# Routing loops written out, with rows scattered straight from the accumulator

**Profiler page.** One profiled execution on the slowest core, in us unless ns is written; L12 is line 12 of the kernel. 1 busy time (PEld: TensorE's weight loads), 2 busy tenths in 40 slices (PEclk: granted clock), 3 DMA queues, 4 the chain that ended last, 5 costly groups with the idle time before them and its releaser, 6 DMA issues.

```text
span 1099.5 us, 21587 instructions
## 1 busy us (share of the span) xinstructions
PE 849.9 (77%) x4994; PEld 600.5 (55%) x4995; DVE 746.5 (68%) x2073; ACT 528.0 (48%) x1549; POOL 609.4 (55%) x598
## 2 busy tenths in 40 slices
PE   1786576999999999999999998865533019999991
PEld 0572333676666666666666665542321018888881
DVE  3754898988988988998999897878482303433331
ACT  1053223676675776776776665653213103333330
POOL 2002775777777777777777777200036633555552
PEclk9896677999989999999999998995555559999996
DMA  6259443544545544545544444524006423656665
GB/s 165 67 136 248 144 120 104 142 137 136 141 125 141 141 127 138 141 130 139 142 129 141 138 126 127 163 64 138 0 30 215 143 94 60 97 92 98 96 97 140
DMA packets 84697, 136.10 MB, mean 124 GB/s; under 512 B 16719, under 2 KB 60106, under 8 KB 84539
## 3 DMA queue, kind: packets, MB, share of 16 engines
q0 software_dynamic: 32576, 79.13, 30.6%
q1 hardware_dynamic: 50667, 55.58, 17.0%
q10 hardware_dynamic: 1360, 0.27, 0.1%
HBM read 109.30 MB, written 35.24 MB: 131 GB/s over the span
## 4 chain that ended last, share of the span: by engine, by line
PE 40%; DMA 13%; DVE 11%; issue 9%; POOL 5%; ACT 2%; DVEq 1%; POOLq 0%; SPq 0%; ACTq 0%
PE banks L1000 14%; DMA result<-msg,work 10%; PE banks L947 10%; PE banks L958 4%; PE banks L935 4%; POOL ring L531 3%; DMA expert_rows<-work 3%; PE banks L1040 2%; DVE work L1306 2%; DVE msg L1316 2%; POOL result L569 1%; DVE fwd L1333 1%; PE banks L1035 1%; PE banks L981 1%; POOL expert_rows L546 1%
## 5 line engine op out<-in xcount | busy, mean ns | idle before, releaser
L531 POOL DMA_INDIRECT ring<-node_tab,src_col x440 | 452.4, 1028 | 165.5 <-issue 127.1
L1000 PE MATMUL banks<-msg,hot 128*128 128x264 f32 x880 | 253.8, 414 | 6.8 <-DVE msg L1316 5.6
L1306 DVE SCALAR_TENSOR_TENSOR work<-work,a_col,banks 128x256 f32<-128x256 f32 x440 | 190.6, 474 | 52.1 <-ACT work L646 32.7
L947 PE MATMUL banks<-hotT,big 128*128 128x256 bf16 x1320 | 196.9, 286 | 17.7 <-DVE big L1286 15.8
L1000 PEld LDWEIGHTS banks<-msg,hot 128*128 128x128 f32 x880 | 153.7, 195 | 49.8 <-DVE msg L1316 30.0
L947 PEld LDWEIGHTS banks<-hotT,big 128*128 x1320 | 133.0, 101 | 55.1 <-issue 29.2
L646 ACT ACTIVATE work<-banks 128x512 f32<-128x512 f32 x220 | 128.9, 587 | 62.5 <-DVE work L1306 31.3
L1316 DVE TENSOR_TENSOR msg<-ring,ex 128x528 f32<-128x528 f32 x220 | 153.3, 697 | 0.0
L659 ACT ACTIVATE xn<-iota_free,drel_col 128x128 f32<-128x128 f32 x440 | 150.0, 390 | 0.0
L569 POOL DMA_INDIRECT result<-msg,work x60 | 94.1, 1569 | 95.2 <-DMA result<-msg,work 65.3
L1079 PE MATMUL banks<-big,ring 128*128 128x256 f32 x488 | 117.0, 383 | 1.3 <-ACT big L810 1.3
(11 more groups left out here) (283 smaller groups left out, 999.6 us busy)
## 6 DMA issues: line engine op xcount, KB each, us to landing
drel_b<-drel_log SPq DMA_DIRECT2D x55, 256.0 KB, 3.5
ring<-expert_rows SPq DMA_DIRECT2D x32, 264.0 KB, 2.8
ring<-node_tab,src_col POOLq DMA_INDIRECT x440, 3.2
ring<-in_L_ffn_expert_w_dram SPq DMA_DIRECT2D x18, 256.0 KB, 6.1
node_tab<-ring SPq DMA_DIRECT2D x5, 680.0 KB, 17.8
x_bias<-in_L_gnn_bias_dram SPq DMA_DIRECT2D x1, 3125.0 KB
x_bias<-in_x_dram POOLq DMA_DIRECT2D x1, 3125.0 KB, 21.6
out_dram<-result SPq DMA_DIRECT2D x1, 3125.0 KB, 11.8
```

Source lines behind the costliest of these rows:

```text
L531: pool.indirect_dma_start(out=gath[:, k % RING, j, :], out_offset=None, in_=node_tab[:, :], in_offset=bass.IndirectOffsetOnAxis(ap=src_col ...
L947: t = mm(bank[2 + k % 2][:, half * EB:(half + 1) * EB], flat(h_parts[:, ds(w, 1), s, half * P:(half + 1) * P]), hotT[:, k % 4, :], start=s ...
L1000: t = mm(bank[4 + m % 2][:, 0:CA], hot[:, m % 3, j, :], msg[:, m % 3, j, :], start=j == 0, stop=j == 1)
L1306: t = dve.scalar_tensor_tensor(prod[:, k % NPR, half, :], renc[:, k % 2, half, :], a_col[:, half, 1:2], bank[2 + k % 2][:, half * EB:(half ...
```

**Starting point.**

| what | value |
|---|---|
| time, median of three runs | 1104.98 us (1103.16 to 1105.42) |
| time of the profiled execution | 1101.57 us |
| span of the profiled execution | 1099.5 us |
| granted TensorE clock, mean | 0.869 of full |
| granted clock, 750 to 770 us | 0.50 |
| TensorE, one hidden multiply of 512 columns (L1040), mean of its 128x512 pieces | 1081 ns |
| VectorE, four windows: divide (L1480) / add x (L1481) | 1.22 / 1.24 us |
| VectorE, statistics (L1484) / normalise (L1499), one window | 0.41 / 0.41 us |
| VectorE, first `choose` (16 windows), from the wait for its logits to the next group | about 789.5 to 804.2 us |
| GpSimd, one scatter (L546) | 0.995 us |
| adds into `result` in the experts, DMA row of the chain | 3.75 us a tile |

**Task.**

```python
x = x + gnn(layernorm(x), ...)            # attention: segment sums, divided by denom
f = layernorm(x)
rh = relu(f @ router_w1 + router_b1)      # 256 -> 128
logits = softmax(rh @ router_w2 + router_b2)   # 6 experts
top_w, top_i = top_k(logits, 2)
routing_weights = softmax(top_w)
x = x + sum over the two picks of routing_weight * expert_pick(f)
```

**Change tried.** The routing is written out group by group, without hardware loops. VectorE divides in place and takes the mean and the deviation; ScalarE normalises each window from `xs` straight into `acc` with a scale and a shift, and `xn2` is gone. TensorE reads the normalised rows from `acc`, with two buffers for the turned rows and for the hidden layer, and its steps of neighbouring groups are interleaved. The picks are made in three parts of 8, 8 and 9 windows instead of 16 and 9. GpSimd scatters each window from `acc` itself, with `place` as its list; `row_ring`, the copy into it and the copy of the places are gone. The constants of the routing are set within the last edge steps instead of after them.

```diff
-            def scatter(i, v):
-                w = RU * i + v
-                pool.wait_ge(s_stage, w + RU + 1)
-                if not first(i):
-                    pool.wait_ge(s_scat[v], 16 * TOPK * i)
-                pool.tensor_copy(place_idx[:, v, :], flat(place[:, ds(w, 1), :])).then_inc(s_pidx, 1)
-                pool.wait_ge(s_pidx, w + 1)
-                for c in range(TOPK):
-                    pool.indirect_dma_start(
-                        out=expert_rows[:, :], out_offset=bass.IndirectOffsetOnAxis(ap=place_idx[:, v, c:c + 1], axis=0),
-                        in_=row_ring[:, v, :], in_offset=None).then_inc(s_scat[v], 16)
...
+            for part in range(len(PARTS)):
+                w0, n = windows_of(part)
+                pool.wait_ge(s_place, part + 1)
+                for w in range(w0, w0 + n):
+                    for c in range(TOPK):
+                        pool.indirect_dma_start(
+                            out=expert_rows[:, :], out_offset=bass.IndirectOffsetOnAxis(ap=place[:, w, c:c + 1], axis=0),
+                            in_=acc[:, w, :], in_offset=None).then_inc(s_scat, 16)
+            pool.wait_ge(s_scat, 16 * TOPK * NW)
             pool.sem_inc(s_scattered, 1)
...
-            def stage(i, v):
-                w = RU * i + v
-                if not first(i):
-                    act.wait_ge(s_scat[v], 16 * TOPK * i)
-                act.activation(row_ring[:, v, :], flat(acc[:, ds(w, 1), :]), ACT.Copy).then_inc(s_stage, 1)
+            def normalise(f):
+                w0, n = NORMS[f]
+                act.wait_ge(s_scale, f + 1)
+                for w in range(w0, w0 + n):
+                    act.activation(acc[:, w, H:ROW], xs[:, w, :], ACT.Identity, bias=shift[:, w:w + 1], scale=rstd[:, w:w + 1]).then_inc(s_norm, 1)
...
+            def turn_group(g):
+                w0, n = TURNS[g]
+                pe.wait_ge(s_norm, w0 + n)
+                if g >= 2:
+                    pe.wait_ge(s_xT2, g - 1)
...
+            turn_group(0)
+            route_hidden(0)
+            turn_group(1)
+            route_logits(0)
+            route_hidden(1)
+            turn_group(2)
+            route_logits(1)
+            route_hidden(2)
+            turn_group(3)
+            rank(0)
+            route_logits(2)
...
+                if T == NK + LATE:
+                    routing_masks()
+                if T == NK + LATE + 4:
+                    routing_rows()
...
+            divide(0)
+            dve.wait_ge(s_xb, 32)
+            spread_of(0)
+            divide(1)
+            scale_of(0)
+            spread_of(1)
...
+            scale_of(3)
+            choose(0)
+            spread_of(4)
+            divide(5)
+            scale_of(4)
+            spread_of(5)
+            scale_of(5)
+            choose(1)
+            choose(2)
```

More of the change, by code:

```diff
@@ L54 @@
 CLEARS = 8
-RU = 4
 GW = 4
-NG = NW // GW
-PA = (NG // 2 + 1) * GW
+TURNS = [(w, min(GW, NW - w)) for w in range(0, NW, GW)]
+NORMS = TURNS[:-2] + [(TURNS[-2][0], NW - TURNS[-2][0])]
+PARTS = ((0, 2), (2, 2), (4, 2))
+PART_OF = (0, 0, 1, 1, 2, 2, 2)
+GROUPS_UPTO = (2, 4, 7)
 TW = 256
@@ L69 @@
 NTP = -(-(NT + 2) // UT) * UT
-assert NW % GW == 1 and RU == GW and PA // GW == NG - PA // GW + 2 and NW % XG == 0
+assert NW % GW == 1 and len(NORMS) == 6 and len(TURNS) == 7 and NW % XG == 0
 assert NB == 2 * BC and NKP % 2 == 0 and NSUB == CH * G and NK % 4 == 0 and NKP >= NK + 4 and CA == ROW
@@ L200, in bass_gnn_moe @@
         key_T, _ = part_of(work, 0, [P, SL])
-        row_ring, at = part_of(work, 0, [P, RU, ROW])
-        rh, at = part_of(work, at, [P, GW * P])
-        xT_g, at = part_of(work, at, [P, 2, GW * P])
+        rh_g, at = part_of(work, 0, [P, 2, GW * P])
+        xT_even, at = part_of(work, at, [P, 2, GW * P])
         late = at
@@ L396, in by_step, with windows_of @@
             return ap.rearrange("p (h s) -> p h s", h=H)
+        def windows_of(part):
+            w0 = NORMS[PARTS[part][0]][0]
+            return w0, sum(NORMS[f][1] for f in range(PARTS[part][0], sum(PARTS[part]))) if part < 2 else NW - w0
         block = ctx.enter_context(nc.Block())
@@ L590, in _ @@
         def _(act):
-            for s, depth in ((s_xkeep, 1), (s_stage, RU), (s_xTt, 2), (s_h1, 2), (s_h2, 2)):
+            for s, depth in ((s_xTt, 2), (s_h1, 2), (s_h2, 2)):
                 act.sem_inc(s, depth)
@@ L730, in _ @@
             act.wait_ge(s_wt2, 16 * WT2_LOADS)
[L733 to L743, removed]
@@ L745, in hidden, with deviation @@
-            def hidden(g, tiles):
-                act.wait_ge(s_rps, g + 1)
-                act.sem_inc(s_gate_act, 1)
-                act.activation(rh[:, 0:tiles * P], bank[2][:, 0:tiles * P], ACT.Relu, bias=rb1[:, 0:1]).then_inc(s_rh, 1)
-            def choose(part, w0, n):
+            def deviation(f):
+                w0, n = NORMS[f]
+                act.wait_ge(s_var, f + 2)
+                act.activation(rstd[:, w0:w0 + n], lt[:, 0, w0:w0 + n], ACT.Sqrt).then_inc(s_std, 1)
+            def normalise(f):
+                w0, n = NORMS[f]
+                act.wait_ge(s_scale, f + 1)
+                for w in range(w0, w0 + n):
+                    act.activation(acc[:, w, H:ROW], xs[:, w, :], ACT.Identity, bias=shift[:, w:w + 1], scale=rstd[:, w:w + 1]).then_inc(s_norm, 1)
@@ new lines, in keep_turned, with hidden @@
+            def keep_turned(g):
+                n = TURNS[g][1]
+                act.wait_ge(s_t2, g + 1)
+                if g >= 2:
+                    act.wait_ge(s_rps, g - 1)
+                act.activation((xT_even, xT_odd)[g % 2][:, :, 0:n * P], banks[:, 2 * (g % 2):2 * (g % 2) + 2, 0:n * P], ACT.Copy).then_inc(s_xT2, 1)
+            def hidden(g):
+                n = TURNS[g][1]
+                act.wait_ge(s_rps, g + 1)
+                if g >= 2:
+                    act.wait_ge(s_lps, g - 1)
+                act.activation(rh_g[:, g % 2, 0:n * P], bank[4 + g % 2][:, 0:n * P], ACT.Relu, bias=rb1[:, 0:1]).then_inc(s_rh, 1)
@@ L751, in choose, with soft, gap @@
+            def soft(part):
+                w0, n = windows_of(part)
                 act.wait_ge(s_soft, part + 1)
                 act.activation(lg[:, w0:w0 + n, 0:NE], lg[:, w0:w0 + n, 0:NE], ACT.Exp).then_inc(s_softe, 1)
+            def gap(part):
+                w0, n = windows_of(part)
                 act.wait_ge(s_gap, part + 1)
                 act.activation(rsm[:, 2, w0:w0 + n], rsm[:, 1, w0:w0 + n], ACT.Exp).then_inc(s_gape, 1)
-            def stage(i, v):
-                w = RU * i + v
-                if not first(i):
-                    act.wait_ge(s_scat[v], 16 * TOPK * i)
-                act.sem_inc(s_gate_act, 1)
-                act.activation(row_ring[:, v, :], flat(acc[:, ds(w, 1), :]), ACT.Copy).then_inc(s_stage, 1)
@@ L763, in group @@
[L763 to L767, removed]
-            deviation(0)
[L770 to L795, removed]
+            deviation(0)
+            normalise(0)
@@ new lines, in _ @@
+            keep_turned(0)
+            deviation(1)
+            normalise(1)
+            hidden(0)
+            keep_turned(1)
+            deviation(2)
+            normalise(2)
+            hidden(1)
+            keep_turned(2)
+            deviation(3)
+            normalise(3)
+            soft(0)
+            hidden(2)
+            gap(0)
+            keep_turned(3)
+            hidden(3)
+            deviation(4)
+            normalise(4)
+            keep_turned(4)
+            deviation(5)
@@ L798, in turned @@
+            normalise(5)
+            hidden(4)
+            keep_turned(5)
+            soft(1)
+            gap(1)
+            hidden(5)
+            keep_turned(6)
+            hidden(6)
+            soft(2)
+            gap(2)
             def turned(t, u, v):
@@ L840, in _ @@
             mm = pe.matmul
-            for s, depth in ((s_t2, 1), (s_l1, 2), (s_l2, 2), (s_l3, 2)):
+            for s, depth in ((s_l1, 2), (s_l2, 2), (s_l3, 2)):
                 pe.sem_inc(s, depth)
@@ L1027, in _ @@
             pe.wait_ge(s_wt2, 16 * WT2_LOADS)
[L1030 to L1033, removed]
+            def turn_group(g):
+                w0, n = TURNS[g]
+                pe.wait_ge(s_norm, w0 + n)
+                if g >= 2:
+                    pe.wait_ge(s_xT2, g - 1)
+                for q in range(n):
                     for kb in range(2):
-                        t = pe.transpose(bank[kb][:, q * P:(q + 1) * P], xn2[:, q, kb * P:(kb + 1) * P], ident[:, :])
+                        t = pe.transpose(bank[2 * (g % 2) + kb][:, q * P:(q + 1) * P], acc[:, w0 + q, H + kb * P:H + (kb + 1) * P], ident[:, :])
@@ L1036, in group, with route_hidden @@
                 t.then_inc(s_t2, 1)
+            def route_hidden(g):
+                n = TURNS[g][1]
                 pe.wait_ge(s_xT2, g + 1)
-                pe.sem_inc(s_gate_pe, 1)
+                if g >= 2:
+                    pe.wait_ge(s_rh, g - 1)
                 for kb in range(2):
```

(128 more changed lines are left out.)

86 lines of the change are left out of this document (10 added, 76 removed).

**Predicted.** The stretch from last edge step to last scatter's landing was taken to set the end: 778 + 64.5 + 3 + 2.4 = 848 us against 897.1, 49 less, so 1104.98 to 1056 us; 1045 to 1068 in 8 of 10 cases.

**Effect.** The edit saved 3.7% of the run time.

The changed kernel takes 1065.23 us (median of four runs, 1056.73 to 1067.04) against 1105.2 us (1103.16 to 1105.48): a ratio of 0.9626, 95% interval 0.958 to 0.9672. The profiled execution took 1066.61 us, with a span of 1064.8 us against 1099.5.

The account below looks back on a forecast made before the run.

Parts of the forecast that it names:

- The main cause: Between last edge step and experts nothing overlaps other stages; the stretch, 736.95 to 897.1 us, sets the end; 49 us less.
- why the scatters were slow: Scatters before the change: a window takes 3.2 us since a buffer is filled only after its older scatters have landed.
- the forecast pace of the changed kernel: Scatters after the change need only GpSimd's issue, as the gathers do: 1.29 us each, 64.5 us for 50.
- the constants go mostly under the edge loop: Routing constants, 4.8 us, set within the last edge steps, were to be mostly hidden there.
- the stretch begins when it did: End of the edge loop: the sum kept the stretch's start at 736.95 us, as in the kernel before.
- TensorE at half clock bounds the router: Router, four-window group: TensorE's own work at half clock bounds it: 3.8 us hidden multiply, 1.9 turning, 1.9 logits.
- the gap: Scatters: GpSimd idles about 3 us because the second part is ready only near 802 us.
- strongest counter-case: Scatters from acc don't overlap, each landing before the next: 3.67 us each, 184 us, kernel near 1172 us; held unlikely.

**Why the prediction was right in direction and nearly in size.**

The forecast was 1056 us, 49 less than before; measured were 40 us less by the medians (1105.2 to 1065.23 us), and 34.7 between the two profiled executions.

**The main cause was foreseen.** The kernel is faster because the stretch between the edge loop and the experts is shorter. Everything between the last add of the edge loop and the landing of the last scatter sets the end, since the experts behind it kept their length (202.4 and 201.4 us). That stretch fell from 160.4 us to 112.4 us, 48 us, by two gains: GpSimd scatters first 39.1 us after the last add instead of 75.7 us (36.7 us), and from the first scatter to the last landing it takes 73.4 us instead of 84.7 (11.3 us). The forecast had 41 and 70 us for the two.

**The earlier start is mostly the written-out router and the missing staging, less the three parts.** With the picks in two parts of 16 and 9 windows again, and all the rest as changed, the first scatter still comes 47.7 us after the last add, 28.0 us earlier than before. By the timelines of that kernel and of the kernel before, 14.8 us of this are the router (48.0 us from the end of the constants to the first operation of the pick, now 33.2 from the last add), 4.8 us the constants that no longer stand there, and some 8 us the way from the finished places (804.2 us) to the first scatter (812.4 us), in which ScalarE, in the order of its program, first waited for the next group's statistics and then copied a window; with the rows in place it is 0.3 us. This split is read from the timelines; no run took the router's new order or the staging away alone. The third part brings the first scatter another 8.7 us forward, of which 2.9 us are left at the end, since GpSimd then idles 6.1 us for the second part.

**Step that failed: why the scatters were slow.** The prediction said that a window took 3.2 us because its buffer is filled only after older scatters have landed. The size was read off rightly (3.25 us in GpSimd's timeline), the reason was wrong. With only GpSimd's copy of the two places put back a window takes 2.71 us; with the two increments of an unread counter put back as well it takes 3.25 us, although there is no buffer. The pace was GpSimd's own sequence: two scatters 2.55 us, the copy 0.16, the increments 0.54, which fall between the copy's wait and the scatter. That the forecast pace of the changed kernel, 1.29 us a scatter, nearly held (1.27) is luck: the change took away the copy and the increments together with the buffers. Without the buffers alone, as the 3.25 us show, the scatters would have kept their pace. The chain of waits misled here: it passes from a landing over ScalarE's copy into the next scatter, as those ended close together, but in the timeline of GpSimd the idle time ahead of the scatter, 0.82 us each time, ends with GpSimd's own copy.

**Step that failed: the constants go mostly under the edge loop.** They made it longer. From VectorE's last correction of the attention logits, which waits for the last gather, to the end of the last add the loop takes 33.8 us before (34.9 in a second trace), 41.7 after, and 35.0 with the constants alone put behind the loop again, where they cost 4.0 us. VectorE is on the chain of those last steps. Each of the four groups of constants takes its own length, 0.64 to 1.36 us, and another 0.84 us until VectorE adds again, in place of the 0.40 us that it had waited for TensorE at every second add; by the distances from add to add the four groups cost 6.4 us. So hiding them lost some 3 us where a gain of nearly 5 had been counted, 7 to 8 us of the difference between the forecast and the profiled execution.

**Step that failed: the stretch begins when it did.** The sum took the end of the edge loop as given. It came 14.3 us later in the profiled execution: 7.9 us by the tail just named, 2.0 us because the correction came later behind the last gather, whose transfer met the load of x, and 4.4 us because the gathers were issued later. The meeting is shown: held back until the gather has landed, the load leaves it 4.0 us instead of 6.8, and the median is 1063.4 us. In both traces of the kernel before, the load was issued 1.8 us after the last gather, in the changed kernel 0.55 us after it. Why it moved so close is not settled, nor is the mean of the gathers' delay: the same gathers took from 593.7 to 599.5 us in kernels with the changed code. The fastest of the four runs of the changed kernel took 1056.73 us, so part of the miss can be this spread; that run has no trace.

**Step off without harm: TensorE at half clock bounds the router.** The prediction let TensorE's own work at half clock, 7.6 us a group of four windows, set the pace. A group follows after 5.7 and 4.9 us. The granted clock was 0.61 in the stretch from 752 to 765 us and 0.88 from 765 to 780, so most of the second stretch ran at the higher of the two levels, 2.4 GHz, with the groups close behind one another, where before the same stage stayed at 0.54 (from 752 to 790 us). The hidden multiplies of the fourth and fifth group, at 786.71 and 800.52 us, took 3.76 and 3.78 us again. What then set the pace was VectorE, which went from its fourth group into the first pick without a wait for the logits, 25.0 us after the last add, where 30 had been estimated; the pick itself then took 13.7 us instead of 11.5, 3.1 of them a wait for ScalarE, which first normalised a group and loaded the table of its exponentials (1.28 us). The two errors in part cancelled: the first scatter came 39 us after the last add, where 41 had been summed.

**Sizes of the rest.** 50 scatters with the gap took 73.4 us to the last landing, where 70 had been summed: the gap was 6.1 us instead of 3, and three of the first four scatters took 1.5 to 2.1 us instead of 0.97. The gap has a cause in the order of ScalarE's program: VectorE, in the second pick, waits 7.07 us for exponentials (801.58 to 808.65 us) while ScalarE works on groups of the third part, which stand ahead of them. Putting the exponentials first could give back up to 6 us, an estimate from the gap alone; no run tried it. The strongest counter-case, that each scatter waits for the landing of the one before, did not occur: 1.27 us from one to the next, with 2.45 us to land. Its price of 3.67 us each was too high besides, since those 2.42 us are counted from the start of a scatter's issue and hold the issue already. The prediction also put the first scatter of the kernel before near 821 us; GpSimd's timeline has it at 812.43, which the sum didn't use.

**What to carry to other kernels.**

When the engine that issues the transfers sets the pace, read the idle time ahead of each of its instructions in its own timeline, and price every bookkeeping instruction in its sequence: increments that nobody waits for cost 0.54 us a window here, more than half of a scatter's 0.97. Small work moved into the last steps of a loop is hidden only if its engine is off the chain there; on the chain it costs its length and a restart each time it is set in, here 0.84 us, so four small groups (6.4 us) cost more than one block behind the loop (4.0 us). A chain of waits is inferred: check a wait that it names against the idle time in the timeline of the engine that is said to wait. And a stretch shortened at its end can begin later: check what the change does to the last steps ahead of it, down to which loads start beside the last gather.

**What the runs showed of the hardware that was not expected.**

The slow scatters at the start of the first part stand beside VectorE's operations with two SBUF inputs of 1,024 or 1,280 elements. VectorE's timeline of the changed kernel in that stretch:

```profile
789.89 1.23 DVE L1504 TENSOR_TENSOR big<-big,acc_mem 128x1024 f32<-128x1024 f32 x1
791.15 1.40 DVE L1506 BATCH_NORM_STATS2 stats<-big 128x6 f32<-128x256 f32 x4
...
793.38 1.49 DVE L1498 TENSOR_TENSOR acc_mem<-acc_mem,work 128x1280 f32<-128x1280 f32 x1
...
795.19 1.48 DVE L1504 TENSOR_TENSOR big<-big,acc_mem 128x1280 f32<-128x1280 f32 x1
```

The scatters of 1.92, 2.11 and 1.51 us (790.08, 793.60, 796.01) began while one of the three additions or products ran; the one at 792.31 us, beside the statistics with one input, took 0.98 us. It isn't the idle time ahead of a part: the first scatter of the second part, at 818.94 us, took 0.96 us after 6.12 us of idle time, beside none of these operations. The Trainium skill, page "GPSIMD Engine Reference", section "Key points", says that GpSimd shares its SBUF interfaces with VectorE and contends with its instructions that have two SBUF inputs. The trace agrees, with up to 1.1 us for one scatter; no run here took the additions away.

The last gather, issued by GpSimd, took 6.8 us beside a load issued by the queue of plain DMAs and 4.0 us without it. The Trainium skill, page "DMA: Bandwidth & Descriptors", section "SWDGE vs HWDGE vs iDMA", says that the two kinds feed different queues of each DMA engine, which serves them in turn. The trace agrees: of the gather's 6.8 us all but the first 0.55 us lay behind the issue of the load, so an earlier issue by that much didn't keep the gather ahead. Where the load was issued 1.8 us after the gather, in the kernel before, ScalarE read the gather's rows 3.8 us after its issue.
